# Weight sums of a ternary feed-forward layer taken one phase earlier, its quantisation streamed through the first tile, inner squares added up on VectorE

### Which function is being tuned?

```python
# layer 0, mixing: k, v, r projections of mixed neighbours, a scan over time
rwkv = sigmoid(r) * wkv(w, time_first, k, v)          # recurrence over 2048 steps
att = einsum('btd,cd->btc', rwkv, Wo)
x = x + layernorm(att)
# layer 0, feed-forward, d = 1024, h = 4096
gamma = mean(abs(W)) + 1e-6                           # for W_fc and for W_proj
Wq = sign(W / gamma) * minimum(round(abs(W / gamma)), 1)
h = gelu(einsum('btd,hd->bth', layernorm(x), Wq_fc))
h = (h - mean(h)) * rsqrt(var(h) + 1e-5) * ln_w + ln_b
x = x + layernorm(einsum('bth,dh->btd', h, Wq_proj))
# layer 1: causal attention (16 heads), then a linear layer with gated low-rank experts
```

### What was edited?

- Phase 1: ScalarE loads both weights in 64 pieces of 128x1024 into one buffer, two in each of the 32 half tiles, and adds up their absolute values into `wsum`. The next load is issued by ScalarE behind each sum. The buffers of the sigmoid go from three to two to make room.
- Phase 2, opening: both thresholds come at once. Two weight buffers take the place of eight. Chunks 0 to 7 are now 512 output columns of the first weight, all of its rows.
- Phase 2, tile 0: `quant(k)` runs between the VectorE steps of the tile, and TensorE waits for the chunk that it needs. The column sums stand behind the first column of the projection.
- Each tile: the squares are added up in float32 on VectorE and folded to 512 columns, and one float32 matmul of ones gives their mean, behind the first column of the projection. The inner mean stays with 32 matmuls. The scaling waits for these alone.

```diff
@@ -113,7 +114,7 @@
     xv = [A.alloc(f"p1_xv{i}", 128, EC * TT, BF16) for i in range(2)]
     kz = [A.alloc(f"p1_kz{i}", 128, HW, F32) for i in range(2)]
     vb = [A.alloc(f"p1_v{i}", 128, HW, BF16) for i in range(3)]
-    sg = [A.alloc(f"p1_sig{i}", 128, HW, BF16) for i in range(3)]
+    sg = [A.alloc(f"p1_sig{i}", 128, HW, BF16) for i in range(2)]
     q = A.alloc("p1_q", 128, 4 * CW, F32)
     ab = A.alloc("p1_ab", 128, 8 * CW, F32)
     g = A.alloc("p1_g", 128, 4 * CW, F32)
...
@@ -502,10 +506,10 @@
             key = ("r", t, h)
             e.wait_ge(pg, GROUP[key] + 1)
             u = 2 * t + h
-            if u >= 3:
-                e.wait_ge(rws, u - 2)
-            e.drain()
-            e.activation(out=sg[u % 3][:, :], in_=bank(key), func=AF.Sigmoid).then_inc(evg, 1)
+            if u >= 2:
+                e.wait_ge(rws, u - 1)
+            e.drain()
+            e.activation(out=sg[u % 2][:, :], in_=bank(key), func=AF.Sigmoid).then_inc(evg, 1)
 
         def out_o(t, h):
             key = ("o", t, h)
...
@@ -545,6 +549,22 @@
             e.drain()
             e.activation(out=dn[:, :], in_=dn[:, :], func=AF.Exp, scale=-1.0).then_inc(rec, 1)
 
+        def w_in(k):
+            if k < 32:
+                src = dr["WfcT"].ap()[128 * (k // 4):128 * (k // 4 + 1),
+                                      D * (k % 4):D * (k % 4 + 1)]
+            else:
+                src = dr["WprT"].ap()[128 * (k - 32):128 * (k - 31), :]
+            e.dma_start(out=wab[:, :], in_=src).then_inc(d_wab, 16)
+
+        def w_abs(k):
+            e.wait_ge(d_wab, 16 * (k + 1))
+            e.activation(out=wab[:, :], in_=wab[:, :], func=AF.Abs, accum_out=wsum[:, k:k + 1])
+            if k + 1 < WSUM_COLS:
+                e.drain()
+                w_in(k + 1)
+
+        w_in(0)
         for j in range(-4, NU + 3):
             i, odd = divmod(j, 2)
             if 0 <= j - 1 < NU:
...
@@ -557,9 +577,12 @@
                     out_o(i - 1, 1)
                 if 0 <= j < NU:
                     exps(j)
+                    w_abs(2 * j)
                 if 0 <= i + 1 < NT:
                     out_k(i + 1, 1)
                     out_v(i + 1, 1)
+                if 0 <= j < NU:
+                    w_abs(2 * j + 1)
             else:
                 if 0 <= i - 2 < NT:
                     rstd2(i - 2)
...
@@ -696,24 +722,27 @@
     c2 = A.alloc("p2_c2", 128, EC, F32)
     c4 = A.alloc("p2_c4", 128, EC * 4, F32)
     on1 = A.alloc("p2_ones_d", 128, 128, BF16)
-    onh = A.alloc("p2_ones_h", 128, 128, BF16)
+    onh = A.alloc("p2_ones_h", 128, 128, F32)
+    onhb = A.alloc("p2_ones_hb", 128, 128, BF16)
     onf = A.alloc("p2_ones_f", 128, 128, F32)
     eps = A.alloc("p2_eps", 128, 1, F32)
-    wsum = A.alloc("p2_wsum", 128, 8, F32)
-    wtot = A.alloc("p2_wtot", 128, 1, F32)
+    wsum = dr["wsum"]
+    wtot = A.alloc("p2_wtot", 128, 2, F32)
     thr = A.alloc("p2_thr", 128, 4, F32)
-    tile_base = A.off
-    wst = [A.alloc(f"p2_wst{i}", 128, 4096, F32) for i in range(8)]
-    junk = A.alloc("p2_wlt", 128, 4096, BF16)
-    A.off = tile_base
-    xin = [A.alloc(f"p2_xin{i}", 128, EC * TT, F32) for i in range(2)]
+    x0in = A.alloc("p2_xin0", 128, EC * TT, F32)
+    wst0_at = A.off
+    x1in = A.alloc("p2_xin1", 128, EC * TT, F32)
+    xin = [x0in, x1in]
     xb = A.alloc("p2_xb", 128, EC * TT, BF16)
     sqx = A.alloc("p2_sqx", 128, EC * TT, BF16)
     xln = A.alloc("p2_xln", 128, EC * TT, BF16)
     hb = A.alloc("p2_hb", 128, HC * TT, BF16)
     h2 = [A.alloc(f"p2_h2_{i}", 128, 2 * TT, BF16) for i in range(4)]
+    wst1_at = A.off
     zt = A.alloc("p2_z", 128, EC * TT, F32)
+    junk_at = A.off
     tmp = [A.alloc(f"p2_tmp{i}", 128, 2 * TT, F32) for i in range(2)]
+    acc2 = A.alloc("p2_sq_acc", 128, 2 * TT, F32)
     var1 = A.alloc("p2_var1", 128, TT, F32)
     rs1 = A.alloc("p2_rstd1", 128, TT, F32)
     varh = A.alloc("p2_varh", 128, TT, F32)
...
@@ -721,19 +750,27 @@
     e2 = A.alloc("p2_e2", 128, TT, F32)
     var3 = A.alloc("p2_var3", 128, TT, F32)
     rs3 = A.alloc("p2_rstd3", 128, TT, F32)
+    end_at = A.off
+    wst = []
+    for at in (wst0_at, wst1_at):
+        A.off = at
+        wst.append(A.alloc(f"p2_wst{len(wst)}", 128, 4096, F32))
+    A.off = junk_at
+    junk = A.alloc("p2_wlt", 128, 4096, BF16)
+    A.off = end_at
 
     ring = pb[0:4]
     hm, hq = pb[4], pb[5]
     sm, sq = pb[6], pb[7]
 
     d_ln = sem("p2_ln_in")
-    d_w = [sem(f"p2_w_in{i}") for i in range(8)]
+    d_w = [sem(f"p2_w_in{i}") for i in range(2)]
     d_x = [sem(f"p2_x_in{i}") for i in range(2)]
     d_st = [sem(f"p2_x2_stored{i}") for i in range(2)]
     init = sem("p2_init")
-    wabs = sem("p2_w_abs_sum")
     wred = sem("p2_w_reduced")
     wbc = sem("p2_w_total")
+    thrs = sem("p2_thresholds")
     tern = sem("p2_w_ternary")
     colmm = sem("p2_colsum_mm")
     colok = sem("p2_colsums")
...
@@ -778,23 +817,31 @@
     def sync(e):
         e.dma_start(out=lnw[:, :], in_=dr["lnw"].ap()).then_inc(d_ln, 16)
         e.dma_start(out=lnb[:, :], in_=dr["lnb"].ap()).then_inc(d_ln, 16)
-        for p in range(8):
-            e.dma_start(out=wst[p][:, :],
-                        in_=dr["WfcT"].ap()[128 * p:128 * (p + 1), :]).then_inc(d_w[p], 16)
-        for p in range(8):
-            e.wait_ge(tern, p + 1)
-            e.dma_start(out=ap3(wst[p], 0, [[4096, 128], [D, 4], [1, D]]),
-                        in_=dr["WprT"].ap().rearrange("(c p) d -> p c d", p=128)
-                        [:, 4 * p:4 * p + 4, :]).then_inc(d_w[p], 16)
-        e.wait_ge(d_ln, 32)
-        e.wait_ge(tern, 16)
-        for i in range(NT):
+        def x_in(i):
             s, t0 = place(i)
             if i >= 2:
                 e.wait_ge(d_st[i % 2], 16 * (i // 2))
             e.dma_start(out=v3(xin[i % 2]),
                         in_=chunk_view(dr["x1"], s, t0, TT)).then_inc(d_x[i % 2], 16)
+
+        x_in(0)
+        for k in range(16):
+            if k >= 2:
+                e.wait_ge(tern, k - 1)
+            if k < 8:
+                e.dma_start(out=ap3(wst[k % 2], 0, [[4096, 128], [TT, EC], [1, TT]]),
+                            in_=dr["WfcT"].ap().rearrange("(c p) h -> p c h", p=128)
+                            [:, :, TT * k:TT * (k + 1)]).then_inc(d_w[k % 2], 16)
+            else:
+                e.dma_start(out=ap3(wst[k % 2], 0, [[4096, 128], [D, 4], [1, D]]),
+                            in_=dr["WprT"].ap().rearrange("(c p) d -> p c d", p=128)
+                            [:, 4 * k - 32:4 * k - 28, :]).then_inc(d_w[k % 2], 16)
+        e.wait_ge(d_ln, 32)
+        e.wait_ge(tern, 16)
+        for i in range(1, NT):
+            x_in(i)
         for b in range(2):
+            e.wait_ge(d_w[b], 128)
             e.wait_ge(d_x[b], 16 * (NT // 2))
 
     def gpsimd(e):
...
@@ -819,32 +867,47 @@
             e.drain()
             e.tensor_tensor(out=lo, in0=src[:, :], in1=hi, op=ALU.subtract)
         e.drain().then_inc(init, 1)
-        for m, dest in ((0, wfq), (1, wpq)):
-            e.wait_ge(wabs, 8 * (m + 1))
-            e.tensor_reduce(out=wtot[:, :], in_=wsum[:, :], axis=AX.X, op=ALU.add).then_inc(wred, 1)
-            e.wait_ge(wbc, m + 1)
-            e.tensor_scalar(out=thr[:, 0:1], in0=pb[m][:, 0:1], scalar1=0.5, scalar2=0.5e-6,
-                            op0=ALU.mult, op1=ALU.add)
-            e.tensor_scalar(out=thr[:, 1:2], in0=pb[m][:, 0:1], scalar1=-0.5, scalar2=-0.5e-6,
-                            op0=ALU.mult, op1=ALU.add)
-            e.drain()
-            for p in range(8):
-                e.tensor_scalar(out=junk[:, :], in0=wst[p][:, :], scalar1=thr[:, 1:2],
-                                scalar2=None, op0=ALU.is_lt)
-                e.drain()
-                e.scalar_tensor_tensor(out=dest[:, 4096 * p:4096 * (p + 1)], in0=wst[p][:, :],
-                                       scalar=thr[:, 0:1], in1=junk[:, :], op0=ALU.is_gt,
-                                       op1=ALU.subtract, saturate=False).then_inc(tern, 1)
-                e.drain()
-        e.wait_ge(colmm, 1)
-        e.tensor_copy(out=c4[:, :], in_=pb[2][:, 0:4 * EC])
-        e.drain()
-        q4 = [ap3(c4, k, [[4 * EC, 128], [4, EC]]) for k in range(4)]
-        e.tensor_tensor(out=c2[:, :], in0=q4[2], in1=q4[3], op=ALU.add)
-        e.tensor_tensor(out=nc1[:, :], in0=q4[0], in1=q4[1], op=ALU.add)
-        e.drain()
-        e.tensor_scalar_mul(out=nc1[:, :], in0=nc1[:, :], scalar1=-1.0)
-        e.drain().then_inc(colok, 1)
+        for m in range(2):
+            e.tensor_reduce(out=wtot[:, m:m + 1], in_=wsum[:, 32 * m:32 * m + 32], axis=AX.X,
+                            op=ALU.add)
+        e.drain().then_inc(wred, 1)
+        e.wait_ge(wbc, 1)
+        for m in range(2):
+            e.tensor_scalar(out=thr[:, 2 * m:2 * m + 1], in0=pb[0][:, m:m + 1], scalar1=0.5,
+                            scalar2=0.5e-6, op0=ALU.mult, op1=ALU.add)
+            e.tensor_scalar(out=thr[:, 2 * m + 1:2 * m + 2], in0=pb[0][:, m:m + 1], scalar1=-0.5,
```

(145 more changed lines are left out.)

### What does the profiler show before the change?

One profiled execution on the slowest core, in us unless ns is written; L12 is line 12 of the kernel. 1 busy time (PEld: TensorE's weight loads), 2 busy tenths in 40 slices (PEclk: granted clock), 3 DMA queues, 4 the chain that ended last, 5 costly groups with the idle time before them and its releaser, 6 DMA issues. The chain is left out here.

```text
span 4054.4 us, 48556 instructions; the slowest of 8 cores (4021.0 to 4054.4 us)
## 1 busy us (share of the span) xinstructions
PE 3061.2 (76%) x16242; PEld 1594.4 (39%) x16454; DVE 2223.2 (55%) x2677; ACT 1823.1 (45%) x2347; POOL 314.1 (8%) x661
## 2 busy tenths in 40 slices
PE   2778777760079999999998599936777856678784
PEld 2666666640034444444443244412233322233331
DVE  3999999973823444445443556533543426444435
ACT  3666666663223333333331122205565744457670
POOL 0000000000000000000000011012210003211100
PEclk8988888875589999999999799966888877788897
DMA  9244444227310111011100744252011130110201
GB/s 200 55 74 74 74 74 74 48 32 234 109 41 1 42 42 42 1 42 42 42 1 21 169 129 130 79 163 77 28 66 67 31 120 21 64 67 28 69 30 53
DMA packets 144063, 278.98 MB, mean 69 GB/s; under 512 B 8144, under 2 KB 84208, under 8 KB 142800
## 3 DMA queue, kind: packets, MB, share of 16 engines
q0 software_dynamic: 60896, 124.20, 13.0%
q1 hardware_dynamic: 82928, 151.66, 12.7%
HBM read 214.75 MB, written 96.73 MB: 77 GB/s over the span
## 5 line engine op out<-in xcount | busy, mean ns | idle before, releaser
L1831 ACT ACTIVATE p_pt<-pd 128x1024 bf16<-128x1024 f32 (+1 forms) x640 | 549.8, 894 | 425.1 <-PE pd L1890 420.9
L1076 PE MATMUL pd<-p_xln,p_wfq 128*128 128x512 bf16 x2006 | 460.3, 381 | 15.9 <-DVE p_xln L869 13.7
L1890 PE MATMUL pd<-p_q,p_k 65*128 65x512 bf16 (+3 forms) x1280 | 381.5, 384 | 119.5 <-ACT p_pt L1831 83.5
L1909 PE MATMUL pd<-p_pt,p_vse 128*128 128x512 bf16 (+3 forms) x1249 | 368.3, 380 | 136.4 <-POOL p_pt L1663 127.5
L1095 PE MATMUL pd<-p_hb,p_wpq 128*128 128x512 bf16 x2008 | 443.5, 379 | 9.6 <-DVE p_z L925 7.4
L1076 PEld LDWEIGHTS pd<-p_xln,p_wfq 128*128 128x128 fp8e4 x2048 | 201.0, 98 | 257.6 <-issue 17.8
L991 ACT ACTIVATE p_hb<-pd 128x512 bf16<-128x512 f32 x256 | 150.1, 597 | 336.8 <-PE pd L1076 336.6
L1095 PEld LDWEIGHTS pd<-p_hb,p_wpq 128*128 128x128 fp8e4 x2048 | 199.8, 98 | 250.8 <-issue 10.7
L617 PE MATMUL pd<-p_xk,p_wk 128*128 128x256 bf16 x1024 | 156.6, 327 | 170.0 <-DVE p_xk L349 170.0
L911 DVE TENSOR_TENSOR p_h<-p_hb 128x1024 bf16<-128x1024 bf16 x128 | 88.3, 690 | 299.9 <-PE pd L1060 213.2
L1720 DVE TENSOR_TENSOR p_ot<-pd,p_rc 64x512 bf16<-64x512 f32 x128 | 88.1, 688 | 294.1 <-ACT p_rc L1841 293.6
(11 more groups left out here) (262 smaller groups left out, 5120.1 us busy)
## 6 DMA issues: line engine op xcount, KB each, us to landing
p_xin<-x SPq DMA_DIRECT2D x16, 2048.0 KB, 11.8
p_xin<-x SPq DMA_DIRECT2D x16, 1024.0 KB
x<-x SPq DMA_DIRECT2D x16, 1024.0 KB, 13.2
x<-p_o_scaled POOLq DMA_DIRECT2D x32, 512.0 KB, 7.5
p_wst<-WfcT SPq DMA_DIRECT2D x8, 2048.0 KB, 16.1
p_wst<-WprT SPq DMA_DIRECT2D x8, 2048.0 KB, 9.0
x<-p_xin POOLq DMA_DIRECT2D x8, 2048.0 KB, 8.1
p_x2t<-x POOLq DMA_DIRECT2D x8, 2048.0 KB, 8.4
```

The costliest lines, as they stand in the source:

```text
L1076: ins = e.matmul(ring[c % 4][:, :], wfq[:, ec * HFF + c * 128: ec * HFF + c * 128 + 128], xln[:, ec * TT:(ec + 1) * TT], start=(ec == 0), ...
L1831: e.activation(out=ptb[G % 4][:, 0:w], in_=sc[G % 2][:, 0:w], func=AF.Exp).then_inc(pex, 1)
L1890: ins = e.matmul(sc[G % 2][:, c0:c0 + w], kst[k % 3][0:65, km * 128:(km + 1) * 128], qst[k % 4][0:65, q0:q0 + w], start=True, stop=True)
L1909: ins = e.matmul(ob[h % 2][:, q0:q0 + w], vse[:, km * VW + off: km * VW + off + 128], ptb[G % 4][:, c0:c0 + w], start=(g == 0 and c0 == 0) ...
```

### How long did it take before?

| what | value |
|---|---|
| time, 3 runs | 4056.57 us median (4053.75 to 4110.06) |
| the profiled execution | 4055.91 us, span of its slowest core 4054.4 us |
| spans of the 8 cores | 4021.0 to 4054.4 us |
| TensorE / VectorE / ScalarE busy | 76% / 55% / 45% of the span |
| idle of the first GELU matmuls (L1076) ended by VectorE | 13.7 us of 15.9 us |

### What was predicted before the run?

VectorE's chunks, accumulations and scaling were taken to bound tile 0. Terms: 4056.6 - 80 (opening) - 14 (tiles) + 32 (phase 1) = 3995 us, range 3950 to 4045.

### Faster or slower?

Change in run time: -0.99%.

The changed kernel takes 0.9901 of the time of the kernel before (95% interval 0.9872 to 0.993): about 4014 us against 4054 us. The profiled execution has a span of 4010.9 us. Disturbed executions are left out of the ratio.

What follows compares the result with a forecast made beforehand.

Steps and rivals of the forecast that it cites:

- -80 us for the opening of phase 2: Phase 2 opening and tile 0: would end about 275 us after the opening instead of 355, gain 80 us.
- -14 us for the tiles: Later phase 2 tiles: net gain 1.2 us a tile, 5.9 in the last, 14 us in all.
- +32 us for phase 1: Phase 1: 64 Abs sums of 1.3 us each on ScalarE, taken as 2 us a tile over 16 tiles.
- 47 us to the first matmul: Phase 2 opening: first matmul needs x, casts, sums, first norm and one chunk, 47 us after phase 2 opens.
- a first tile that VectorE bounds: Tile 0: VectorE has 15 chunks (105 us), 16 accumulations (33 us) and scaling (11 us) before the first projection column can end.
- The rival in which loads are waited for: Phase 1: each Abs waits for its load, 4 us per half, 32 halves, about 4120 us; slower by over 2%: 0.05.
- where ScalarE takes the logarithm that VectorE waits for: Phase 1: one of four Abs falls right ahead of the logarithm; with another's possible load wait, 2 us a tile.
- a new wait: Turn between tiles: casts end 19.4 us after the projection opens, TensorE wants them at 14.8, so it waits 4.6 us.

### Why was the prediction right in the total and wrong in a term?

The forecast was 3995 us with a range of 3950 to 4045. The kernel took about 4014 us, 1.0% less than before where 1.5% was forecast. Three terms made the forecast: -80 us for the opening of phase 2, -14 us for the tiles, +32 us for phase 1. Measured in the traces they are -91.5, +26.4 and +27.7 us. The two later phases, whose code is the same, add -6.1 us, as the two traces show different cores; the means over eight cores differ by 0.3 us there. The tiles went the other way than forecast by 40 us. That the total still came out within 20 us is in part luck, as the opening and phase 1 were each better than forecast, by 11.5 and 4 us.

**The main cause.** The kernel is faster because the quantisation left the front of phase 2: the opening and the first tile together take 264.8 us and not 356.3. With the squares summed by matmuls as before, and this part and the weight sums in phase 1 kept, the kernel took 0.9781 of the old time. The other part, the squares added up on VectorE, is a loss: alone in the old kernel it took 1.0091 of the old time. How the gain divides between the sums that moved to phase 1 and the streaming was not tested.

**The opening, right in its steps and a little small.** The forecast was 47 us to the first matmul and a first tile that VectorE bounds. Measured: 47.6 us, then 149.6 us from the first matmul (1001.60) to the end of the wait for the last chunk (1151.20), as forecast by the VectorE work of 15 chunks, the squares and the scaling, 105 + 33 + 11 = 149 us. Of the 275 us forecast for opening and tile 0, 79 were left for the column sums and the other seven projection columns, and these took 67.6 (1151.20 to 1218.80). The column sums themselves took 9.7 us (1154.34 to 1164.07) where 11 were forecast, so it is mainly the columns that had been put too high. This is nearly all of the 11.5 us that the gain was too small by.

**Phase 1, right within 4 us.** Of the 32 us forecast for 64 absolute sums, 27.7 came. Without the loads and sums the next phase opened at 931.0 us and not 954.0, close to the 926.3 of the old kernel. Each sum takes ScalarE 1.7 us with the issue of the next load (615.78 to 617.50) where 1.3 were forecast, so 110 us of its time in all, and 17 of the 64 sums also waited for their load, 32.1 us together. The rival in which loads are waited for, 4 us in each of 32 half tiles or 128 us, came true for a quarter of that on ScalarE. Only a fifth of the 142 us reached the end. VectorE is busy 91% of phase 1 and ScalarE 66% (60 to 900 us in the kernel before), so ScalarE has room. The forecast put the price where ScalarE takes the logarithm that VectorE waits for. There VectorE's wait rose from 12.0 to 28.5 us, which is 16.5 of the 27.7 us; how the rest divides stays open.

**The tiles: the step that failed.** The forecast said that a tile gives up 31 matmuls (6.8 us), pays 0.9 us for a float32 one and 4.6 us for a new wait, and so gains 1.2 us. (In fact 32 matmuls went, 6.9 us.) It saw the right wait and put it too small, and it left out what follows a wait: the tile got 4.9 us longer (132.5 to 137.4). What was measured in the turn from tile 1 to 2 and behind it:

- The wait of TensorE for the casts is 6.04 us and not 4.6. The casts end 21.9 us behind the start of the projection (1286.08 to 1307.99), where 19.4 were forecast, and TensorE wants them at 16.1 (1302.20), where 14.8 were forecast.
- Behind that pause the granted clock is 0.51, the lower level of 1.2 GHz, and the first eight sums take 3.14 us and not 1.72: +1.4 us, not in the sum at all. This turn is a mild one. In others all sixteen sums are slow, and over the six turns the loss is 1.3 to 3.0 us, 2.0 on average. By the Trainium skill, "TensorE: Matmul & The Clock Gate", section "What's actually happening", the engine idles at 1.2 GHz and runs at 2.4 GHz when busy. The trace agrees: 1.00 up to the pause, 0.51 in the eight sums behind it, 1.00 again from 1311.4 us.
- From the start of the first projection column to that of the second 9.06 us pass and not 6.91. This is 0.94 us for the float32 matmul and the rest for short waits for VectorE (0.25 and 0.41 us) and between the two kinds of matmul: 2.15 us where 0.9 was forecast. The Trainium skill, "FP8 and Floating Point Precision", section "TensorE Precision Notes", gives a true float32 matmul four passes. The trace agrees, as 0.94 us is 4.4 times the 0.216 us of one bf16 matmul of this size.
- TensorE waits 1.37 us for a GELU where it did not wait before. ScalarE takes the root of the outer norm ahead of that GELU, and VectorE has the variance for it later: 11.2 us behind the start of the sums (1372.08 to 1383.28) and not 10.0 (1432.26 to 1442.22 in the kernel before).

Together 6.04 + 1.42 + 2.15 + 1.37 = 11.0 us against 6.9 us saved: +4.1 us, of the 4.5 us by which this tile is longer. With 2.0 us for the slow sums it is +4.7 of the 4.9 us of the average tile. Six turns at 4.9 us make 29.4, and the last tile, which has no next input to cast, leaves a gain of about 3 us where 5.9 were forecast.

**Why the turn is late: two gates.** The variance of the inner norm now closes behind the first projection column, and ScalarE takes its root before it casts the next input. This the forecast had. What it lacked is the second gate. VectorE adds 1.22 us to every inner step, so that a step of it takes 4.6 us and TensorE's 3.9. It writes the last tile's residual 5.4 us ahead of the projection and not 18.8, and the buffer is stored and loaded again that much later. In the changed kernel this gate is hidden behind the first; it bars the way once the first is open. With the casts put before the root alone the kernel took 0.9852 of the old time, and the casts then waited 12.66 us for their input. With the residual early alone, by taking VectorE's steps of the last tile's norm two at a time, it took 0.9924 and 4014.3 us at best, no less than the 4012.7 us with neither, and with the same 6.03 us of waiting. With both, the wait was gone, a tile took 129.3 us, and the profiled execution 3963.4 us. It has the accumulation on VectorE still, so in the steady tiles this loss is one of order and not of VectorE's work as such. In the first tile the work itself counts, since VectorE bounds it: with matmuls of ones it was 21.0 us shorter.

### What carries over to other kernels?

Weight preparation that stands alone at the front of a phase was worth streaming into the first tile here, though it made that tile much longer (217.2 us from its first matmul to the next tile's, against 132.5 for a steady tile before). Price it by the engine that will bound the tile, and keep all other work off that engine there. Work moved from the bounding engine to one that is half idle also moves the time at which that engine does its other duties: follow each of them (a residual that frees a buffer, a variance that starts a root) to what it releases. When one gate is opened and little is gained, look what the released instruction now waits for before the theory is dropped: of two gates in front of one instruction, each shows nothing when opened alone, or only a part.

### What did the runs show of the hardware that was not expected?

A pause of TensorE costs more than its length. Stretches of the changed kernel (start:end and length, busy time of PE, PEld, DVE, ACT, POOL, then the granted clock):

```profile
1302.00:1308.00 6.00, 0.20 (x1) 0.00 (x0) 0.00 (x0) 5.99 (x7) 0.00 (x0) 0.69 0.00 0
1308.00:1311.20 3.20, 2.96 (x8) 1.06 (x9) 0.00 (x0) 0.00 (x0) 0.00 (x0) 0.51 0.00 0
1311.40:1325.00 13.60, 13.60 (x65) 6.15 (x64) 9.57 (x10) 1.35 (x2) 0.00 (x0) 1.00 0.00 0
```

The mean clock over the pause is 0.69 and behind it 0.51, so the clock had already fallen before the pause of 6.04 us was over. With the casts put before the root the pauses were 3.3 to 4.5 us, and only two of six were followed by slow sums (2.97 and 3.19 us for eight, 1.89 in the others). This is why a pause made shorter gave back more than its own time: the six pauses shrank from 36.2 to 21.9 us together, 14.3 us less, but phase 2 from 1249.8 to 1226.3, 23.5 us less. The slow sums give the other 9.0 us: they lost 12.0 us in the six turns of the changed kernel and 3.0 here.

A load issued by ScalarE is not free for it. ScalarE in phase 1 of the changed kernel, in order of time:

```profile
615.78 1.04 ACT L562 ACTIVATE p_w_abs<-p_w_abs 128x1024 f32<-128x1024 f32 x1
616.72 0.19 ACT L562 ACTIVATION_READ_ACCUMULATOR p_w_abs<-p_w_abs 128x1 f32 x1
616.96 0.34 ACTq L558 DMA_DIRECT2D p_w_abs<-WprT  x1
617.50 1.01 ACT L494 COPY p_kz<-pd 128x1024 f32<-128x1024 f32 x1 [0.59 <-issue]
```

From the end of the sum to the next operation 0.59 us pass, a third of the 1.72 us that a sum takes. About half of this is the load. Behind the last of the 64 sums, which issues none, the next operation follows after as little as 0.30 us (cores 3 and 5).
